# Cross attention of a decoder layer: one pass of scores with the queries in partitions, and exponentials turned by TensorE

## The chip, the cores and the metric

The kernel runs on one core of a Trainium2 chip, in one launch. The metric is the device time in microseconds, lower is better. Every time below comes from runs on the chip or from the profile of one execution.

## What is computed

A decoder layer of 4 sequences of 1024 tokens and 512 channels: a Mamba block in both directions, a cross attention over a context, and a routed attention, each added to the stream. The change is in the cross attention alone (16 heads of 32 channels, causal, with a key mask):

```python
Q = (q @ W_q.T + b_q).reshape(b, -1, NH, HD).transpose(0, 2, 1, 3)   # q = layernorm(x)
K = (k @ W_k.T + b_k)...   ; V = (v @ W_v.T + b_v)...                # k = v = ctx_1024
scores = jnp.einsum('bhqd,bhkd->bhqk', Q, K) / math.sqrt(HD)
scores = jnp.where(causal, -jnp.inf, scores)
scores = jnp.where(padding_mask[:, None, None, :], -jnp.inf, scores)
attn = jax.nn.softmax(scores, axis=-1)
out = jnp.einsum('bhqk,bhkd->bhqd', attn, V)
out = out.transpose(0, 2, 1, 3).reshape(b, -1, H) @ W_o.T + b_o
```

## The kernel before

`cross_attention` handles the 4 batches one after the other. Its engines run in order, each its own list of steps; `body` and `order` write one common order out by hand, every engine takes the steps that it has a part in, and semaphores join them.

A batch first turns the normalized x and the context by TensorE (`src`, 16 steps) and projects them (`kq`, 16 steps of 12 matmuls; `v`, 8 steps of 12). The q and k rows go to HBM in a high and a low part and come back by `load` into one tile per head, with the parts stacked in 96 partitions, so that one fp32r matmul makes an accurate product. Heads go in 4 groups of 4 (g = 0 to 3, hh = 0 to 3); a sequence has 8 tiles of 128 queries or keys (NT).

Softmax needs each row's maximum first. So the scores are made twice:

- Pass 1 (`pass1`, L1781 and L1782, step `p1`): for query tile i, queries in partitions, keys 0 to 128(i+1) in the free dimension, into one of two PSUM tiles of two banks (`s1`). DVE reduces it to a maximum (L1708), which frees the tile. The last matmul adds the causal triangle.
- `rows`/`maxima` (step `max`): the maxima of a group are turned to rows (L1789), copied by ACT with a minus sign (L1617) and sent by 4 DMAs to partition 97 of the q tiles (L1623).
- Pass 2 (`pass2`, L1799 and L1802, step `p2`): the scores again, now with keys in partitions and up to 512 queries in the free dimension, in two PSUM banks (`gen`); the row of maxima is one more row of the product. ACT takes the exponential into SBUF (L1610). There are NP = 12 such blocks for a head.
- `weigh` (L1815, step `av`): for each block the 4 heads' matmuls write 32 rows each of one bank, once with the values as weights (the output) and once with ones (the sums of the exponentials).
- `norm` and `part`: ACT copies output and sums (L1632, L1633), DVE takes 4 reciprocals of 128x128 (L1714), POOL multiplies (L1559), a DMA moves the result to oT (L1520).

Pass 1 of the next group stands spread between the blocks of pass 2 of this one. Pass 1 of group 0 runs ahead, with two `v` or `kq` steps between its tiles. `output` (L1827, step `o`) multiplies by W_o, 4 of its 8 steps inside the last group's last blocks, 4 after it.

## Time and profile before

| | us |
|---|---|
| runs, median of 3 | 4962.91 (4958.37 to 4964.97) |
| the profiled execution, its own time | 4957.13 |
| its span | 4955.4 |
| cross attention (first to last instruction) | 2350 to about 3990 |
| second batch, first score (L1781) to the end of its last weighing (L1815) | 2847.1 to 3150.7 |

The span is the time between the first and the last recorded instruction of the core. Busy time of an engine is a sum over stages with different limits; a matmul's duration contains its latency, so two that follow each other overlap in the record, and what one costs is read from start to start. A batch of the cross attention takes 401 to 404 us from its first score to that of the next (2443.9, 2847.1).

### The profile page before, as it was taken

Reading aid. Unit: us, or ns where it says so; the run is one execution under the profiler, and the core shown is the slowest. Engines: PE = TensorE matmul, PEld = TensorE weight load, DVE = VectorE, ACT = ScalarE, POOL = GpSimd, SP = SyncE. Lnnn points to the kernel's source line nnn. Section 1 sums busy time; section 2 is a strip of 40 time slices with the busy share of each in tenths; the row PEclk is TensorE's granted clock in tenths of the full one; section 3 lists DMA queues with packets and bytes.
Section 4 is the critical chain, followed back from the end, with each engine's and each line's share of the span. In section 5 each row is a group of like instructions: output and inputs, shape, how many; then the busy total and the mean of one; then the engine's idle time right before and its main releaser. Section 6 shows DMA issues by size and latency. Waiting matters only on the chain. (4 is left out here: it accounts for less than half of the span.)

```text
span 4955.4 us, 62809 instructions
## 1 busy us (share of the span) xinstructions
PE 4350.5 (88%) x22936; PEld 2991.9 (60%) x23000; DVE 3101.4 (63%) x6572; ACT 1484.8 (30%) x2991; POOL 1044.2 (21%) x631
## 2 busy tenths in 40 slices
PE   7999999996899899896689779779888869999999
PEld 5666666764666666664544444454364447877777
DVE  5877887774788888886543345244244356666664
ACT  3333333332333333332134124214214411111111
POOL 1333333341344445445000000100100000000000
PEclk8999999997999999998888989888898879999999
DMA  2011110102111111101421321331132130100000
GB/s 97 34 35 37 37 38 23 37 19 91 37 40 34 42 46 39 46 33 35 145 81 35 118 83 48 107 93 54 54 114 75 41 102 26 35 26 26 30 26 22
DMA packets 146922, 265.55 MB, mean 54 GB/s; under 512 B 27188, under 2 KB 33336, under 8 KB 146616
## 3 DMA queue, kind: packets, MB, share of 16 engines
q1 hardware_dynamic: 144568, 261.27, 16.0%
q8 instruction: 184, 3.01, 0.3%
q14 instruction: 122, 1.00, 0.1%
q10 hardware_dynamic: 2048, 0.27, 0.0%
HBM read 164.58 MB, written 88.08 MB: 51 GB/s over the span
## 5 line engine op out<-in xcount | busy, mean ns | idle before, releaser
L1708 DVE TENSOR_REDUCE xa_mx<-xa_s 128x1 f32<-128x1024 f32 (+7 forms) x512 | 371.2, 746 | 340.6 <-PE xa_s L1782 333.0
L1610 ACT ACTIVATE xa_src<-xa_gen 128x512 f32<-128x512 f32 (+3 forms) x768 | 357.2, 491 | 542.5 <-PE xa_gen L1802 394.5
L1799 PE MATMUL xa_gen<-xa_qa,xa_ka 98*128 98x512 f32 (+3 forms) x768 | 347.9, 482 | 85.1 <-ACT xa_src L1610 53.5
L72 PE MATMUL ff_wb<-ff_w_hi,ff_st_hi 128*128 128x512 f32 x768 | 325.2, 423 | 17.5 <-DVE ff_parts L2295 11.5
L1559 POOL TENSOR_TENSOR xa_kq<-xa_kq 128x512 f32<-128x512 f32 x32 | 40.7, 1271 | 1369.6 <-DVE xa_kq L1714 1369.6
L1781 PE MATMUL xa_s<-xa_ka,xa_qa 97*128 97x512 f32 (+3 forms) x768 | 254.6, 397 | 79.4 <-DVE xa_mx L1708 55.7
L1799 PEld LDWEIGHTS xa_gen<-xa_qa,xa_ka 98*128 98x128 f32 x768 | 165.5, 218 | 250.6 <-issue 120.7
L73 PE MATMUL ff_wb<-ff_w_hi,ff_st_lo 128*128 128x512 f32 x768 | 312.1, 406 | 0.0
L74 PE MATMUL ff_wb<-ff_w_lo,ff_st_hi 128*128 128x512 f32 x768 | 310.5, 404 | 0.0
L837 DVE SCALAR_TENSOR_TENSOR mb_cv<-mb_xc,mb_cw,mb_cv 128x256 f32<-128x256 f32 x432 | 252.9, 622 | 35.4 <-ACT mb_xc L659 34.3
L2063 POOL TENSOR_TENSOR ff_mixed<-ff_at,ff_rw 128x1024 f32<-128x1024 f32 x32 | 61.0, 1905 | 884.4 <-DVE ff_at L2323 884.4
L1122 PEld LDWEIGHTS mb_yb<-mb_xdt,mb_decay 128*128 128x128 f32 x1024 | 202.6, 203 | 73.8 <-ACT mb_yT L732 40.5
L1190 PE MATMUL mb_ib<-mb_wc,mb_yT 128*128 128x512 f32 x512 | 239.5, 612 | 1.8 <-DVE mb_y L960 1.0
L1190 PE MATMUL mf_ib<-mf_wc,mf_yT 128*128 128x512 f32 x512 | 236.2, 605 | 1.8 <-DVE mf_y L960 1.0
L1122 PEld LDWEIGHTS mf_yb<-mf_xdt,mf_decay 128*128 128x128 f32 x1024 | 193.5, 194 | 70.2 <-ACT mf_yT L732 39.8
L2295 DVE TENSOR_TENSOR ff_parts<-ff_wb,ff_rw 128x512 f32<-128x512 f32 x192 | 132.3, 689 | 156.7 <-PE ff_wb L74 156.3
L837 DVE SCALAR_TENSOR_TENSOR mf_cv<-mf_xc,mf_cw,mf_cv 128x256 f32<-128x256 f32 x432 | 191.4, 480 | 46.4 <-ACT mf_xc L659 45.3
L1781 PEld LDWEIGHTS xa_s<-xa_ka,xa_qa 97*128 97x128 f32 x768 | 148.9, 207 | 101.0 <-DVE xa_mx L1708 57.4
L1122 PE MATMUL mb_yb<-mb_xdt,mb_decay 128*128 128x64 f32 x1024 | 179.7, 261 | 30.7 <-ACT mb_yT L732 30.5
L1714 DVE RECIPROCAL xa_kq<-xa_kq 128x128 f32<-128x128 f32 x128 | 114.4, 925 | 137.5 <-ACT xa_kq L1633 137.5
L1122 PE MATMUL mf_yb<-mf_xdt,mf_decay 128*128 128x64 f32 x1024 | 173.5, 254 | 30.1 <-ACT mf_yT L732 29.9
L1815 PE MATMUL xa_acc<-xa_src,xa_vv 128*32 128x512 f32 (+3 forms) x1536 | 193.0, 579 | 0.0
(513 smaller groups left out, 11342.2 us busy)
## 6 DMA issues: line engine op xcount, KB each, us to landing
xa_qa<-xa_q_dram SPq DMA_DIRECT2D x384, 64.0 KB, 2.0
xa_ka<-xa_k_dram SPq DMA_DIRECT2D x384, 64.0 KB, 2.0
xa_q_dram<-xa_kq SPq DMA_DIRECT2D x32, 512.0 KB, 2.8
...
```

The source lines that it names most:

```text
L72: nc.tensor.matmul(out, w_hi, x_hi, start=first, stop=False)
L73: nc.tensor.matmul(out, w_lo, x_hi, start=False, stop=False)
L74: return nc.tensor.matmul(out, w_hi, x_lo, start=False, stop=last)
L837: last = v_.scalar_tensor_tensor(cv[:, m, :], xc[:, m, o:o + GN], cw[:, m, j:j + 1], cv[:, m, :], ALU.mult, ALU.add)
L1122: last = mm(yb["y", c, h // 8][:, h % 8 * HP:(h % 8 + 1) * HP], decay[:, (NQ * c + q) % ER, h % Q4, :], xdt[:, c % 2, h * HP:(h + 1) * HP] ...
L1190: last = mm(ps[:], yT[:, k, :], wc[:, k, :], start=k == 0, stop=k == KI - 1)
L1610: a_.activation(pe_x[:, s % 2, hh, 0:w], gen["p2", g, s, hh][:, 0:w], ACT.Exp, scale=XSCALE)\
L1708: v_.tensor_reduce(mx[:, g % 2, i, hh:hh + 1], s1[g, hh, i][:, 0:(i + 1) * P], AX.X, ALU.max)\
L1781: mm(ps[:, a:b], qa[s][0:ROW_MAX, i * P:(i + 1) * P], ka[s][0:ROW_MAX, a:b], start=True, stop=b < n)
L1799: last = mm(ps[:, 0:n], ka[sl][0:ROW_MAX + 1, j * P:(j + 1) * P], qa[sl][0:ROW_MAX + 1, a:a + n], start=True, stop=not diagonal)
L1815: last = mm(ps[hh * XD:(hh + 1) * XD, c:c + n], ones[:] if ones_ else vv[:, j, g * HG + hh, :], pe_x[:, s % 2, hh, 0:n], start=j == 0, sto ...
L2295: v_.tensor_tensor(parts[:, j * EH:(j + 1) * EH, :], wb["w", n, c][:].rearrange("p (e d) -> p e d", e=EH), bcast(rw[:, r, t, j * EH:(j + 1 ...
```

## The change

The scores are made once. A step is now one query tile i of one group g, 32 of them in a batch (`TILES`), and the row's minimum of the negated scores, the exponential and its sum are all taken from the same PSUM tile:

- W_q and b_q are scaled by -1/sqrt(32), and mask and causal triangle change sign. `score` makes negated scores with queries in partitions, in `s1`; the tile is now free only after the exponential (`p_ready`), not after the reduction.
- `minima` (DVE) reduces to a column; `exps` (ACT) computes exp(min - s) into SBUF (`pq`, one buffer per head) with the column as bias, and its accumulation gives the sum of the row (`sums`).
- `turn` (TensorE) turns each 128x128 block of exponentials by an identity, 1 to 4 blocks to a bank of `gen` (`packs`); banks with even number are copied to SBUF (`pT`, one buffer) by ACT, odd ones (`by_vector`) by DVE.
- `weigh` multiplies one 128-query tile: 4(i+1) matmuls of 128 columns for the 4 heads. The matmuls with ones are gone.
- After query tiles 3 and 7, DVE takes the reciprocals of 128x16 sums (`recip`), TensorE spreads them over channels and queries with 16 matmuls against the identity (`spread`), and DVE copies them out and multiplies (`scaled`). POOL has no part left in it.
- Pass 2, `max` and its DMAs, the copies of L1632 and L1633, and 8 of 16 memsets at the start are gone. Four of the eight k tiles now lie in `st_hi`, so the loads of group 1 wait until all projections are done; they stand at tile 6 of group 0. Two of the four `o` steps inside the last group move behind it.

```diff
+def packs(i):
+
+    if i == 0:
+        return [[(hh, 0) for hh in range(HG)]]
+    if i == 1:
+        return [[(hh, j) for hh in (a, a + 1) for j in range(2)] for a in (0, 2)]
     out = []
+    for hh in range(HG):
+        for a in range(0, i + 1, QT):
+            out.append([(hh, j) for j in range(a, min(i + 1, a + QT))])
...
+    def score_at(g, i, hh):
+        return (g * NT + i) * HG + hh
...
+    def by_vector(i, k):
+
+        return k % 2 == 1 or i == 0
...
+        ka = [sb(f"ka{i}", [P, S], F32R) for i in range(HG)] + [st_hi[:, k, :] for k in range(KD)]
+        maskf = sb("rows", [P, S], F32R)[XD:XD + 1, :]
+        pT = sb("pT", [P, max(len(p) for p in PACK), BANK])
...
+        pq = src[:].rearrange("p (h r) n -> p h (r n)", r=2)
+        mn = sb("mn", [P, 2, HG])
+        sums, rs = sb("sums", [P, NQB, QT, HG]), sb("rs", [P, NQB, QT, HG])
+        os = [res] + [kq[:, 0].bitcast(F32)] * (NHG - 1)
...
+            scale = []
+            for n in range(len(TILES) + 1):
+                now, last = TILES[n] if n < len(TILES) else None, TILES[n - 1] if n else None
+
+                def turns(hh):
+                    if last:
+                        for k, pack in enumerate(PACK[last[1]]):
+                            if pack[-1][0] == hh:
+                                yield "turn", (*last, k)
+
+                def one(what, hh):
+                    if now:
+                        yield what, (*now, hh)
+
+                if scale:
+                    yield "scale", scale.pop()
+                yield from turns(0)
+                yield from turns(1)
+                yield from one("score", 0)
+                yield from turns(2)
+                yield from one("exp", 0)
+                yield from one("score", 1)
+                yield from turns(3)
+                yield from one("exp", 1)
+                yield from one("score", 2)
+                for _ in range(2):
+                    if todo and n > 0:
+                        yield todo.pop(0)
+                done = last and last[1] % QT == QT - 1
+                if done:
+                    yield "recip", (last[0], last[1] // QT)
+                if last:
+                    yield "av", last
+                if done:
+                    yield "spread", (last[0], last[1] // QT)
+                    scale.append((last[0], last[1] // QT))
+                yield from one("exp", 2)
+                yield from one("score", 3)
+                yield from one("exp", 3)
+                if now and now[1] == NT - 1 and now[0] + 2 < NHG:
+                    yield from loads(now[0] + 2)
+                if not todo and n == 6:
+                    yield from loads(1)
+                if now and now[0] == NHG - 1 and now[1] > QT + 1:
+                    yield "o", now[1] - QT - 2
+            yield "scale", scale.pop()
+            yield "o", QT - 2
+            yield "o", QT - 1
...
+            if what == "score":
+                s1 += [(n, p_ready, score_at(*n))]
+            if what == "turn":
+                gen += [(("turn", *n), ptv_ready if by_vector(*n[1:]) else pta_ready, taken_at(*n))]
+            if what == "av" and n[1] % QT == 0:
+                acc += [(("o", n[0], n[1] // QT), head_ready, NQB * n[0] + n[1] // QT)]
+            if what == "spread":
+                gen += [(("spread", *n), head_ready, NQB * n[0] + n[1])]
...
+                        if g == 1:
+                            sp.wait_ge(kq_full.sem, kq_full.at(it, 4 * NHG - 1))
+                            sp.wait_ge(v_full.sem, v_full.at(it, NT - 1))
...
+                def exps(g, i, hh):
+                    n, w = score_at(g, i, hh), (i + 1) * P
                     if n == 0:
                         act.wait_ge(srcT_full.sem, srcT_full.at(it, 2 * NT - 1))
+                    act.wait_ge(mx_ready.sem, mx_ready.at(it, n))
+                    if n >= HG:
+                        a, b = divmod(g * NT + i - 1, NT)
+                        k = max(k for k, pack in enumerate(PACK[b]) if any(h == hh for h, _ in pack))
+                        act.wait_ge(turn_full.sem, turn_full.at(it, turn_at(a, b, k)))
+                    act.wait_ge(rs_ready.sem, rs_ready.at(it, NQB * (g - 1) + i // QT))
+                    a_.activation(pq[:, hh, 0:w], s1[g, i, hh][:, 0:w], ACT.Exp, scale=-1.0, bias=mn[:, i % 2, hh:hh + 1],
+                                  accum_out=sums[:, i // QT, i % QT, hh:hh + 1]).then_inc(p_ready.sem, 1)
+
+                def turned(g, i, k):
+                    if by_vector(i, k):
+                        return
+                    w = len(PACK[i][k]) * P
+                    act.wait_ge(turn_full.sem, turn_full.at(it, turn_at(g, i, k)))
+                    act.wait_ge(av_full.sem, av_full.at(it, g * NT + i - 1))
+                    a_.activation(pT[:, k, 0:w], gen["turn", g, i, k][:, 0:w], ACT.Copy).then_inc(pta_ready.sem, 1)
...
+            for t in qa:
+                last = v_.memset(t[ROW_MASK:ROW_MASK + 1, :].bitcast(F32), 1.0)
...
+                def minima(g, i, hh):
+                    n = score_at(g, i, hh)
                     dve.wait_ge(s1_full.sem, s1_full.at(it, n))
+                    dve.wait_ge(p_ready.sem, p_ready.at(it, n - 2 * HG))
+                    v_.tensor_reduce(mn[:, i % 2, hh:hh + 1], s1[g, i, hh][:, 0:(i + 1) * P], AX.X, ALU.min).then_inc(mx_ready.sem, 1)
+
+                def turned(g, i, k):
+                    if not by_vector(i, k):
+                        return
+                    w = len(PACK[i][k]) * P
+                    dve.wait_ge(turn_full.sem, turn_full.at(it, turn_at(g, i, k)))
+                    dve.wait_ge(av_full.sem, av_full.at(it, g * NT + i - 1))
+                    v_.tensor_copy(pT[:, k, 0:w], gen["turn", g, i, k][:, 0:w]).then_inc(ptv_ready.sem, 1)
+
+                def recip(g, b):
+                    dve.wait_ge(p_ready.sem, p_ready.at(it, score_at(g, QT * (b + 1) - 1, HG - 1)))
+                    dve.wait_ge(bc_full.sem, bc_full.at(it, NQB * (g - 1) + b))
+                    v_.reciprocal(rs[:, b].rearrange("p t h -> p (t h)"), sums[:, b].rearrange("p t h -> p (t h)")).then_inc(rs_ready.sem, 1)
+
+                def scaled(g, b):
+                    dve.wait_ge(bc_full.sem, bc_full.at(it, NQB * g + b))
+                    dve.wait_ge(av_full.sem, av_full.at(it, g * NT + QT * (b + 1) - 1))
+                    dve.wait_ge(o_moved[b].sem, o_moved[b].at(it, g - 1))
+                    if g == 0:
+                        dve.wait_ge(stored[b].sem, stored[b].at(it, -1))
+                    if g == 1:
+                        dve.wait_ge(kq_stored[0].sem, kq_stored[0].at(it, 2 * NHG - 1))
+                    v_.tensor_copy(os[g][:, b, :], gen["spread", g, b][:]).then_inc(sp_ready.sem, 1)
+                    dve.wait_ge(sp_ready.sem, sp_ready.at(it, NQB * g + b))
+                    v_.tensor_tensor(os[g][:, b, :], acc["o", g, b][:], os[g][:, b, :], ALU.mult).then_inc(head_ready.sem, 1)
...
+                def score(g, i, hh):
                     h = g * HG + hh
                     s = h % SLOTS
                     if i == 0:
                         pe.wait_ge(front_loaded[s].sem, front_loaded[s].at(it, 6 * (h // SLOTS) + 6))
                     if i == QT:
                         pe.wait_ge(back_loaded[s].sem, back_loaded[s].at(it, 6 * (h // SLOTS) + 5))
+                    ps = s1.open(pe, it, (g, i, hh))
...
+                def turn(g, i, k):
+                    pe.wait_ge(p_ready.sem, p_ready.at(it, score_at(g, i, PACK[i][k][-1][0])))
+                    ps = gen.open(pe, it, ("turn", g, i, k))
+                    for n, (hh, j) in enumerate(PACK[i][k]):
+                        last = tr(ps[:, n * P:(n + 1) * P], pq[:, hh, j * P:(j + 1) * P], ident[:])
+                    last.then_inc(turn_full.sem, 1)
+
+                def weigh(g, i):
+                    for v in (False, True):
+                        mine = [k for k in range(len(PACK[i])) if by_vector(i, k) == v]
+                        if mine:
+                            done = ptv_ready if v else pta_ready
+                            pe.wait_ge(done.sem, done.at(it, taken_at(g, i, mine[-1])))
+                    pe.wait_ge(v_ready.sem, v_ready.at(it, max(i, 0) if g == 0 else NT - 1))
+                    b, c = i // QT, i % QT * P
+                    ps = acc.open(pe, it, ("o", g, b)) if c == 0 else acc["o", g, b]
+                    at = {block: (k, n * P) for k, pack in enumerate(PACK[i]) for n, block in enumerate(pack)}
+                    for j in range(i + 1):
                         for hh in range(HG):
+                            k, a = at[hh, j]
+                            last = mm(ps[hh * XD:(hh + 1) * XD, c:c + P], vv[:, j, g * HG + hh, :], pT[:, k, a:a + P],
+                                      start=j == 0, stop=j == i, skip_group_check=True)
                     last.then_inc(av_full.sem, 1)
+
+                def spread(g, b):
+                    pe.wait_ge(rs_ready.sem, rs_ready.at(it, NQB * g + b))
+                    ps = gen.open(pe, it, ("spread", g, b))
+                    for t in range(QT):
+                        for hh in range(HG):
+                            last = mm(ps[hh * XD:(hh + 1) * XD, t * P:(t + 1) * P], rs[:, b, t, hh:hh + 1].broadcast_to([P, XD]), ident[:],
+                                      start=True, stop=True, skip_group_check=True)
+                    last.then_inc(bc_full.sem, 1)
```

The order of the work. TensorE before, one block of 512 queries in group 0 with keys in partitions (xa_gen), with pass 1 of the next group between (xa_s) and its weighing:

```order
L1799 MATMUL xa_gen<-xa_qa,xa_ka 128x512
L1802 MATMUL xa_gen<-xa_later_k,xa_ident_b 128x128
L1781 MATMUL xa_s<-xa_ka,xa_qa 128x256
L1782 MATMUL xa_s<-xa_later_q,xa_ident_b 128x128
L1781 MATMUL xa_s<-xa_ka,xa_qa 128x256
L1782 MATMUL xa_s<-xa_later_q,xa_ident_b 128x128
L1815 MATMUL xa_acc<-xa_src,xa_vv 32x128 x4
L1815 MATMUL xa_acc<-xa_src,xa_ones 32x128 x4
```

Each row is one matmul or a run of equal ones; the block's scores, two scores of pass 1, and four matmuls each for values and ones.

TensorE now, tile 7 of group 1: turns of tile 6 are xa_gen<-xa_ident,xa_src (7 blocks for each of 4 heads), scores xa_s, weighing xa_acc:

```order
L1799 MATMUL xa_gen<-xa_ident,xa_src 128x128 x14
L1792 MATMUL xa_s<-xa_st,xa_qa 128x512 x2
L1793 MATMUL xa_s<-xa_later_q,xa_ident_b 128x128
L1799 MATMUL xa_gen<-xa_ident,xa_src 128x128 x7
L1792 MATMUL xa_s<-xa_st,xa_qa 128x512 x2
L1793 MATMUL xa_s<-xa_later_q,xa_ident_b 128x128
L1799 MATMUL xa_gen<-xa_ident,xa_src 128x128 x7
L1792 MATMUL xa_s<-xa_st,xa_qa 128x512 x2
L1793 MATMUL xa_s<-xa_later_q,xa_ident_b 128x128
L1815 MATMUL xa_acc<-xa_pT,xa_vv 32x128 x28
L1792 MATMUL xa_s<-xa_st,xa_qa 128x512 x2
L1793 MATMUL xa_s<-xa_later_q,xa_ident_b 128x128
```

The scores of four heads now stand one at a time between the turns, and the last of them stands behind the weighing.

DVE in such a tile (of group 3; behind its first rows the same in every group): copies of turned blocks and the reductions to minima:

```order
L1708 COPY xa_pT<-xa_gen 128x384 x2
L1700 TENSOR_REDUCE xa_mn<-xa_s 128x1
L1708 COPY xa_pT<-xa_gen 128x384
L1700 TENSOR_REDUCE xa_mn<-xa_s 128x1
L1708 COPY xa_pT<-xa_gen 128x384
L1700 TENSOR_REDUCE xa_mn<-xa_s 128x1 x2
```

ACT in the same kind of tile (row one begins with copies for heads 0, 1 and 2 of the tile before):

```order
L1625 ACTIVATE xa_pT<-xa_gen 128x512 x3
L1616 ACTIVATE xa_src,xa_sums<-xa_s,xa_mn 128x1024
L1625 ACTIVATE xa_pT<-xa_gen 128x512
L1616 ACTIVATE xa_src,xa_sums<-xa_s,xa_mn 128x1024 x3
```

On both engines the copies that TensorE's next turn waits for stand in the same queue as the reduction and the exponential that its next score waits for.

SP, the loads of group 1: the last stores of k, the first result's move, which waits for all projections, then the loads:

```order
L1501 DMA xa_k_dram<-xa_kq 128x2x512 x4
L1527 DMA xa_st<-xa_res 128x512
L1501 DMA xa_k_dram<-xa_kq 128x2x512 x2
L1518 DMA xa_qa<-xa_q_dram 32x512 x3
L1518 DMA xa_st<-xa_k_dram 32x512 x3
L1520 DMA xa_st<-xa_rows 1x16x64
```

## Rows read from the trace of the kernel before

**Rows 1.** Page, part 1: busy time of the engines
```profile
PE 4350.5 (88%) x22936; PEld 2991.9 (60%) x23000; DVE 3101.4 (63%) x6572; ACT 1484.8 (30%) x2991; POOL 1044.2 (21%) x631
```
**Rows 2.** Waits of PE, second batch, scores to last weighing: total, times, longest
```profile
PE xa_s L1781 <- DVE xa_mx L1708: 14.6, 14, 2.0
PE xa_gen L1799 <- ACT xa_src L1610: 14.3, 19, 2.5
PE xa_s L1781 <- DMA xa_ka<-xa_rows: 6.2, 2, 3.8
```
**Rows 3.** Stretches: busy us (instructions) by engine, then clock, DMA share, GB/s
```profile
2847.12:3150.74 303.62, 257.89 (x1593) 136.35 (x1591) 124.96 (x171) 104.05 (x220) 13.96 (x11) 0.90 0.22 63
```
**Rows 4.** Timeline of PE: scores and weighing at full clock; start, duration, instruction
```profile
2576.60 0.30 PE L1781 MATMUL xa_s<-xa_ka,xa_qa 97*128 97x128 f32 x1
...
2576.83 0.30 PE L1781 MATMUL xa_s<-xa_ka,xa_qa 97*128 97x128 f32 x1
...
2577.99 0.42 PE L1815 MATMUL xa_acc<-xa_src,xa_vv 128*32 128x128 f32 x8
2578.23 0.40 PE L1815 MATMUL xa_acc<-xa_src,xa_ones 128*32 128x128 f32 x8
2578.56 0.45 PE L1799 MATMUL xa_gen<-xa_qa,xa_ka 98*128 98x384 f32 x1
```
**Rows 5.** Timeline of PE, second batch: widest score of the first group
```profile
2857.00 0.70 PE L1781 MATMUL xa_s<-xa_ka,xa_qa 97*128 97x512 f32 x2
2857.54 0.23 PE L1782 MATMUL xa_s<-xa_later_q,xa_ident_b 128*128 128x128 bf16 x1
```
**Rows 6.** Timeline of PE: eight turns of 128x128 at full clock (last layer)
```profile
4515.77 1.04 PE L2417 MATMUL ff_tb<-ff_ident,ff_mixed 128*128 128x128 f32 x8
4516.56 0.48 PE L72 MATMUL ff_wb<-ff_w_hi,ff_st_hi 128*128 128x512 f32 x1
```
**Rows 7.** Timeline of PE: the same turns in the first batch, low clock
```profile
2387.65 1.94 PE L1742 MATMUL xa_s<-xa_ident,xa_src 128*128 128x128 f32 x8 [0.65 <-DVE xa_st L1665]
```
**Rows 8.** Groups by shape on DVE and ACT: busy us, mean ns of one
```profile
L1610 ACT ACTIVATE xa_src<-xa_gen 128x512 f32<-128x512 f32 x384 | 217.5, 598 | 233.5 <-PE xa_gen L1802 118.7 <-PE xa_gen L1799 106.2
...
L1708 DVE TENSOR_REDUCE xa_mx<-xa_s 128x1 f32<-128x1024 f32 x64 | 77.9, 1222 | 50.8 <-PE xa_s L1782 49.8
...
L1708 DVE TENSOR_REDUCE xa_mx<-xa_s 128x1 f32<-128x128 f32 x64 | 17.4, 287 | 174.6 <-PE xa_s L1782 174.2
...
L1647 DVE MEMSET xa_qa<- 2x1024 f32 x8 | 7.3, 912 | 1.4 <-issue 1.4
```
**Rows 9.** Other layers: copy out of PSUM, reading of an accumulator, min/median/max ns
```profile
L970 DVE COPY mf_state<-mf_dec x4: 684/685/685, 129.5 to 922.7; 128x512 f32<-128x512 f32 x4
...
L2085 ACT ACTIVATION_READ_ACCUMULATOR ff_squares<-ff_xs x32: 185/188/205, 4005.6 to 4825.0; 128x1 f32 x32
```
**Rows 10.** Groups by shape, last layer: the exponential with a bias, widest
```profile
L2111 ACT ACTIVATE ff_pt<-ff_s,ff_nm 128x1024 f32<-128x1024 f32 x4 | 4.5, 1116 | 26.1 <-DVE ff_nm L2315 26.1
```
**Rows 11.** Timeline of DVE: two 0.69 us instructions back to back
```profile
2789.06 1.29 DVE L1665 TENSOR_TENSOR xa_st<-xa_s,xa_st 128x512 fp32r<-128x512 f32 x2 [0.84 <-ACT xa_st L1590]
```
**Rows 12.** Timeline of DVE: two value tiles in a row
```profile
2841.79 0.69 DVE L1700 TENSOR_TENSOR xa_vv<-xa_gen,xa_bvr 128x512 f32<-128x512 f32 x1 [2.11 <-PE xa_gen L74]
2844.59 0.69 DVE L1700 TENSOR_TENSOR xa_vv<-xa_gen,xa_bvr 128x512 f32<-128x512 f32 x1 [2.11 <-PE xa_gen L74]
```
**Rows 13.** Timeline of SP: loads of the second batch's first group
```profile
2860.19 0.50 SPq L1513 DMA_DIRECT2D xa_ka<-xa_rows  x1
```
**Rows 14.** Stretches with PE busy under 7 of 8 us
```profile
2564.00:2572.00 8.00, 5.50 (x29) 2.74 (x28) 0.00 (x0) 1.98 (x6) 0.00 (x0) 0.61 0.01 2
...
2676.00:2684.00 8.00, 5.18 (x38) 2.49 (x37) 2.01 (x2) 2.98 (x7) 0.00 (x0) 1.00 0.01 2
...
2748.00:2756.00 8.00, 6.08 (x46) 2.83 (x46) 1.25 (x2) 1.83 (x5) 0.00 (x0) 1.00 0.27 99
```
**Rows 15.** Stretch of turns alone, first batch, columns as in rows 3
```profile
2381.00:2391.00 10.00, 5.82 (x24) 4.43 (x24) 6.07 (x9) 4.36 (x7) 0.00 (x0) 0.50 0.79 281
```

250 lines of the change are left out of this document (52 added, 198 removed).

## The prediction

> **What bounds the kernel now.** The page's first part [rows 1] says that TensorE is busy for 88% of the span, but a matmul's duration holds its latency, so I read what things cost from start to start. The change touches only the cross attention. From a batch's first score (2847.1) to the end of its last weighing (3150.7) pass 303.6 us; TensorE is busy for 258 of them, DVE for 125, ACT for 104, and the granted clock is 0.90 [rows 3]. The waits of TensorE there are short: 14.6 us for the maxima in 14 waits, 14.3 us for exponentials in 19, 6.2 us for the loads of k [rows 2]. So this stage is bounded by TensorE's work and its clock, and DVE and ACT have room on average. Work taken from TensorE is worth its time only if the new order keeps it as busy.
>
> **What TensorE gains.** At the full clock (2.4 GHz) a 128-wide score with its triangle takes 0.23 us to the next start [rows 4], a 1024-wide one 0.54 + 0.04 = 0.58 us [rows 5]; eight tiles of a head come to about 3.2 us, a group of 4 heads to 12.9. The weighing of 128 queries by 128 keys for 4 heads takes 0.24 us with the values, and 0.24 to 0.33 with the ones, whose end shows in the next start [rows 4]. Before, a group costs 12.9 (pass 1), about 13.5 (pass 2, the same columns), 36 x 0.24 = 8.6 twice, and 0.9 for the turned maxima: 44.5 us. After, it costs 12.9, 8.6, two spreads of 16 small matmuls (no row; four weighings of four heads are 4 x 0.24 to 4 x 0.33, I take 1.0, being the same shape), and 144 turns. Eight turns take 0.79 us [rows 6], which is 0.10 each; with a small allowance for the starts at each bank's wait I take 0.107, so 15.4 us. Sum: 38.9. TensorE saves 5.6 us in a group, 22 in a batch, 90 in the kernel, if it never waits more than now.
>
> **What ACT and DVE get.** The exponential of 1024 columns takes 1.12 us [rows 10], and with accumulation a read of the accumulator follows, 0.19 [rows 9]: 1.31. Narrower ones go down by 0.107 per 128 columns to 0.37 + 0.19. A copy of a bank is 0.60 on ACT [rows 8] and 0.685 on DVE [rows 9]; narrower copies on DVE have no row here: I take the reduction of the same width, 0.29 for 128 columns [rows 8], about 0.41 and 0.55 for 256 and 384 (they cannot be under the 0.18 of tiny DVE copies; nothing suggests more than 0.685). Per group ACT then has 32 exponentials (29.8 us) and 21 copies (12.3): 42. DVE has 32 reductions (23.9), 22 copies (11.6), two scalings of 1.4 and reciprocals: 39. TensorE has 39. Three engines now carry nearly the same, in a loop through two score tiles, two turn banks, and one buffer each for pq and pT. So the group is set by the loop and not by a sum.
>
> **The loop, laid out for tile 7.** Time 0 is the end of TensorE's last score of tile 6. I start each instruction when the one before it on its engine and the one that it waits for are done, with 0.2 us from TensorE to another engine and 0.05 otherwise (as between the starts in the timeline). DVE reduces that score until 1.3; ACT, after it, its exponential until 2.55, and only then copies the first turned bank, until 3.15. TensorE has turned two banks by 0.75 and stands until 3.2, since both turn banks are full. Its next two turns end at 3.95, DVE's copy at 4.7, score 0's minimum at 6.0, the next copy at 6.55, score 1's minimum at 7.75, the last copy at 8.3. The weighing (7 x 0.23) ends at 9.95 and the last score at 10.6. TensorE's own work in it is 28 turns, 4 scores and the weighing, 7 us. Every tile laid out so: 10.9 (tile 0, with the turns of tile 7 and a spread), 3.9, 4.0, 5.5, 7.6 (spread), 8.6, 9.3, 10.6, together 60.3. Back to back, two instructions of 0.69 take 1.29 [rows 11], so about 30 neighbours on this path save 0.08 each: 57.8 us a group, against 38.9 of TensorE's work.
>
> **The batch at full clock.** Four groups 231.2 (with the last tile's turns and weighing). The first tile waits for its loads: heads are loaded one after the other, the fourth head's mask row is issued at 2860.2 [rows 13] and lands 2 us later, while the first score starts at 2847.1; before, head 0's eight tiles and projections filled that time, now all four heads are wanted at once: 15.4 us for a tile. Ten value and key steps of 2.8 us [rows 12] stand between score 2 and the weighing, where nothing else can use TensorE: 28. Two `o` steps overlap the wait after a tile's last score but for 1.2 each: 2.4. The other two run behind the weighing while the last result is scaled and moved, where TensorE waits for that move before: nothing, and without that cover 6.3. Sum: 276.8 us, against 303.6 at clock 0.90.
>
> The loads of group 1 (52 DMAs at about 0.45 us an issue, 23 us) begin when the projections end in tile 5, and tiles 6 and 7 are 20 us long; later heads are wanted later still, so I charge nothing; if they were late, up to 5 us a batch. POOL's multiplication and the 4 DMAs of the maxima leave SP, ACT and POOL with less, off the path but for a wait of some 5 us a batch before group 0, which is in the 303.6.
>
> **The clock.** At 1.2 GHz TensorE's own work doubles to 78 us a group and is the bound; projections are 5.1 us each, so the batch would be 312 + 15.4 + 51 + 5 = 383.4. With a share f of the time at the low level a batch costs 276.8 + 106.6 f. The break-even, with 1.8 us a batch for the setup below, lies at f = 0.27, a mean clock of 0.87. TensorE will stand idle for about 2 us at a stretch in each of the tiles 4 to 7 and 0. In eight stretches of the first batch where it was busy under 7 of 8 us, the clock was 0.57 to 1.00, 0.81 in the mean [rows 14], of which the first, one between and the last stand there. I take f = 0.37: 316.2 us, 12.6 more than before, 50.5 for four batches.
>
> The turns bring a doubt of their own. In a stretch of 10 us of turns alone with TensorE busy for 5.8 us the clock was 0.50 throughout [rows 15], and eight turns took 1.94 us there [rows 7]. The Trainium skill, TensorE: Matmul & The Clock Gate, Part 4: PE-mode transpose, states that transposes do not count as busy for the clock in the way that matmuls do; by that rule the 15.4 us of turns in a group would not hold the clock up, and f would be near 1. The trace agrees in that stretch, but in other stretches with turns the clock stayed high, and it can show neither alone.
>
> **Setup.** 8 memsets of 0.91 us fewer on DVE ahead of the first statistics [rows 8]: -7.3 us, once.
>
> **Sum.** 4957.1 (the profiled execution's own time, 5.8 us under the median of the runs) + 50.5 - 7.3 = 5000.3. Forecast: 5000 us, slower by 0.9%. What a measurement of this kernel can tell from no change is 0.2%, 10 us.
>
> **Rivals.**
> 1. The clock holds as before (0.90 or better). For it: before, TensorE waits too, and the mean is 0.90; the projection steps keep it up. Against: idle time per tile is larger. f = 0.2 gives 298.1 us a batch, 4 x -5.5 - 7.3 = -29: 4928. At 0.95 it is 4886, at full clock 4843. It decides for faster from f under 0.27. Chance 0.27.
> 2. The engines run ahead of each other more than my layout allows, since a step such as a short tile's exponential fills a gap that I counted, and a group costs what ACT has, 42 us. Then a batch is about 214 and the kernel 4590. Against: score tiles are held until the exponential ends, and the copy stands behind it in ACT's queue. Chance 0.04.
> 3. The clock stays at 1.2 GHz, because half of TensorE's instructions in it are turns: 4 x 79.8 - 7.3 = +312: 5269. Chance 0.11.
>
> **How the numbers follow.** The forecast has 0.58, its own range 4948 to 5130: f from 0.25 to 0.5 gives 4950 to 5056, and unknown prices add: weighing groups at 0.33 instead of 0.24 give 3.2 us a group, 52 in all; late loads 20; `o` without cover 25; my layout may be 3% off either way, 30. From rival 1 the range takes what lies above 4870, from rival 3 what lies below 5160. Faster by over 0.2%: rivals 1 and 2 and a little of the forecast's low end, 0.34. Same: 0.08. Slower: 0.58.
>
> **What would show it.** Right: in a group, tiles 4 to 7 take 8 to 12 us each, TensorE waits for ACT's copy (xa_pT) once in each for about 2 us, the first tile of a batch lasts about 15 us and waits for loads, and first score to last weighing takes 310 to 325 us at a clock near 0.8. Wrong: TensorE's waits for copies and exponentials under 8 us a group, or a granted clock above 0.87 there; a stretch at 0.5 would be rival 3. The statistics of the first batch should start 7 us sooner.

## The result and the profile after

| | us |
|---|---|
| changed kernel, median of 8 runs | 4946.45 (4941.94 to 4955.88) |
| kernel before, same chip, median of 8 runs | 4964.86 (4958.37 to 4974.06) |
| ratio | 0.9961, 95% interval 0.9950 to 0.9972 |
| profiled execution after, its span | 4942.9 (before 4955.4) |

Faster by 0.4%, where I forecast slower by 0.9%; the interval of the ratio leaves out 1. The page after, first part (busy time) and the granted clock in 40 slices:

```profile
span 4942.9 us, 72319 instructions
...
PE 4265.0 (86%) x26456; PEld 3148.5 (64%) x26456; DVE 3215.5 (65%) x6884; ACT 1666.5 (34%) x3487; POOL 1003.8 (20%) x597
...
PEclk9999999997999999999698989888989889999999
```

The four batches of the stage, first score to the end of the last weighing. Columns as in [rows 3]: length, busy time of PE, PEld, DVE, ACT and POOL, granted clock, DMA share, GB/s. Before:

```profile
2443.90:2754.30 310.40, 266.00 (x1593) 139.87 (x1592) 125.16 (x171) 104.62 (x220) 13.92 (x11) 0.87 0.21 62
2847.10:3150.80 303.70, 257.97 (x1593) 136.35 (x1591) 125.02 (x171) 104.05 (x220) 13.96 (x11) 0.90 0.22 63
3246.00:3563.90 317.90, 276.47 (x1593) 145.58 (x1592) 125.63 (x171) 105.19 (x220) 13.94 (x11) 0.84 0.20 60
3659.30:3962.60 303.30, 259.74 (x1593) 137.62 (x1591) 125.09 (x171) 104.12 (x220) 13.93 (x11) 0.90 0.22 63
```

After:

```profile
2448.80:2752.20 303.40, 232.93 (x2418) 175.35 (x2420) 157.18 (x251) 151.07 (x346) 3.80 (x3) 0.90 0.21 61
2848.40:3151.50 303.10, 232.47 (x2417) 175.94 (x2419) 157.34 (x251) 150.91 (x346) 3.80 (x3) 0.90 0.21 61
3247.80:3558.60 310.80, 237.61 (x2417) 180.93 (x2419) 156.94 (x251) 151.15 (x346) 3.79 (x3) 0.88 0.20 59
3653.50:3957.40 303.90, 233.84 (x2418) 176.18 (x2420) 157.18 (x251) 151.06 (x346) 3.79 (x3) 0.89 0.20 61
```

The reader is to see two things. TensorE lost 31 us of busy time a batch (265.0 to 234.2 in the mean), and the batch became only 3.5 us shorter (308.8 to 305.3). And the clock stood at 0.8925 in the mean, not at the 0.81 of [rows 14]. Where the freed time went is in the waits of TensorE in the second batch (total, times, longest), to be held against [rows 2]:

```profile
PE xa_gen L1799 <- ACT xa_pT L1625: 28.0, 20, 2.3
PE xa_s L1792 <- DMA xa_ka<-xa_rows: 13.9, 3, 6.1
PE xa_s L1792 <- ACT xa_src L1616: 12.3, 23, 0.9
PE xa_gen L1799 <- DVE xa_kq L1725: 5.7, 3, 1.9
```

The first is the wait that the layout had foreseen. The timeline of the second batch between tiles 6 and 7 of group 1 (start, duration, instruction; in brackets the idle time before it and its releaser), with TensorE's first turns of tile 6 and what ACT does meanwhile:

```profile
2998.20 0.93 PE L1799 MATMUL xa_gen<-xa_ident,xa_src 128*128 128x128 f32 x7
...
2998.40 1.09 DVE L1700 TENSOR_REDUCE xa_mn<-xa_s 128x1 f32<-128x896 f32 x1 [1.03 <-PE xa_s L1793]
...
2999.53 1.01 ACT L1616 ACTIVATE xa_src<-xa_s,xa_mn 128x896 f32<-128x896 f32 x1 [1.02 <-DVE xa_mn L1700]
...
3000.52 0.59 ACT L1625 ACTIVATE xa_pT<-xa_gen 128x512 f32<-128x512 f32 x1
...
3001.26 0.95 PE L1799 MATMUL xa_gen<-xa_ident,xa_src 128*128 128x128 f32 x7 [2.12 <-ACT xa_pT L1625]
```

Two banks are turned by 2999.1, and ACT stands idle for 1.02 us with a full bank before it: its next instruction in order is exponential 3, which waits for the minimum. TensorE goes on only after ACT's copy behind that, and has stood for 2.12 us.

### The profile page after: what moved, and what is told of

It reads as the page before. It is cut to its first block and busy times, and to the rows that moved or that the text cites. A ratio compares the mean times of both kernels' runs of the same rounds, so it can differ in the third digit from the quotient of the medians.

```text
span 4942.9 us, 72319 instructions
## 1 busy us (share of the span) xinstructions
PE 4265.0 (86%) x26456; PEld 3148.5 (64%) x26456; DVE 3215.5 (65%) x6884; ACT 1666.5 (34%) x3487; POOL 1003.8 (20%) x597
## 5 line engine op out<-in xcount | busy, mean ns | idle before, releaser
L1700 DVE TENSOR_REDUCE xa_mn<-xa_s 128x1 f32<-128x896 f32 (+7 forms) x512 | 385.9, 756 | 290.3 <-PE xa_s L1793 278.7
L1799 PE MATMUL xa_gen<-xa_ident,xa_src 128*128 128x128 f32 x2304 | 381.8, 305 | 156.3 <-ACT xa_pT L1625 112.4
L1616 ACT ACTIVATE xa_src<-xa_s,xa_mn 128x896 f32<-128x896 f32 (+7 forms) x512 | 378.0, 740 | 397.4 <-DVE xa_mn L1700 395.1
L1799 PEld LDWEIGHTS xa_gen<-xa_ident,xa_src 128*128 128x128 f32 x2304 | 286.7, 158 | 194.5 <-ACT xa_src L1616 154.0
L1563 POOL TENSOR_TENSOR xa_res<-xa_res,xa_bor 128x512 f32<-128x512 f32 x32 | 40.5, 1270 | 1584.0 <-DMA xa_res<-after_mamba_dram 1584.0
L1708 DVE COPY xa_pT<-xa_gen 128x512 f32<-128x512 f32 (+3 forms) x352 | 186.3, 529 | 170.5 <-PE xa_gen L1799 167.2
L837 DVE SCALAR_TENSOR_TENSOR mb_cv<-mb_xc,mb_cw,mb_cv 128x256 f32<-128x256 f32 x432 | 248.9, 612 | 35.5 <-ACT mb_xc L659 34.3
L1625 ACT ACTIVATE xa_pT<-xa_gen 128x512 f32<-128x512 f32 x336 | 196.2, 584 | 189.2 <-PE xa_gen L1799 189.1
L1792 PE MATMUL xa_s<-xa_ka,xa_qa 97*128 97x512 f32 (+3 forms) x384 | 149.2, 447 | 80.2 <-DMA xa_ka<-xa_rows 55.4
L1122 PE MATMUL mf_yb<-mf_xdt,mf_decay 128*128 128x64 f32 x1024 | 172.2, 252 | 29.8 <-ACT mf_yT L732 29.6
L72 PEld LDWEIGHTS ff_wb<-ff_w_hi,ff_st_hi 128*128 128x128 f32 x768 | 147.9, 193 | 52.1 <-DVE ff_w_lo L2173 18.3
```

The costliest lines, as they stand in the source:

```text
L72: nc.tensor.matmul(out, w_hi, x_hi, start=first, stop=False)
L837: last = v_.scalar_tensor_tensor(cv[:, m, :], xc[:, m, o:o + GN], cw[:, m, j:j + 1], cv[:, m, :], ALU.mult, ALU.add)
L1122: last = mm(yb["y", c, h // 8][:, h % 8 * HP:(h % 8 + 1) * HP], decay[:, (NQ * c + q) % ER, h % Q4, :], xdt[:, c % 2, h * HP:(h + 1) * HP] ...
L1616: a_.activation(pq[:, hh, 0:w], s1[g, i, hh][:, 0:w], ACT.Exp, scale=-1.0, bias=mn[:, i % 2, hh:hh + 1], accum_out=sums[:, i // QT, i % QT ...
L1625: a_.activation(pT[:, k, 0:w], gen["turn", g, i, k][:, 0:w], ACT.Copy).then_inc(pta_ready.sem, 1)
L1700: v_.tensor_reduce(mn[:, i % 2, hh:hh + 1], s1[g, i, hh][:, 0:(i + 1) * P], AX.X, ALU.min).then_inc(mx_ready.sem, 1)
```

## The experiments

Ratios are to the kernel before on the same chip. Differences to the changed kernel are differences of ratios (its own is 0.9961), times 4965 us. Two theories: **A**, the loop between the engines sets the stage; **B**, TensorE's work at the granted clock does.

**1. The first bank copied ahead of exponential 3.**

```diff
-                def turns(hh):
+                def turns(hh, tile=last):
...
-                if scale:
-                    yield "scale", scale.pop()
-                yield from turns(0)
...
                 yield from one("score", 3)
+                if now and scale:
+                    yield "scale", scale.pop()
+                yield from turns(0, now)
                 yield from one("exp", 3)
```

> The changed kernel with the first turned bank copied by ACT ahead of the fourth exponential instead of behind it; TensorE's own order and work are as they were. Theory A (the loop sets the cross attention: TensorE stands until ACT has copied the first bank behind exponential 3; 112 us of TensorE's waits in the stage are for the release of that bank): these waits of up to 2.3 us go from tiles 4 to 7 and 0, about 1.5 to 2 us in each of some 64 tiles, -60 to -120 us, unless the fourth exponential, now 0.6 us later, is waited for by the next score instead (then at least -20). Theory B (the sum of TensorE's instructions at the granted clock is still the bound, and the waits are only where it happens to rest): within 10 us of the changed kernel.

4841.92 us, ratio 0.9757 (0.9731 to 0.9783): 101 us under the changed kernel. TensorE's work is the same, and so is its order, except that two `o` steps a batch now stand behind the first turns of the tile instead of ahead of them. TensorE's waits in the whole stage of the changed kernel:

```profile
PE xa_gen L1799 <- ACT xa_pT L1625: 112.4, 83, 2.3
PE xa_s L1792 <- DMA xa_ka<-xa_rows: 55.4, 12, 6.1
PE xa_s L1792 <- ACT xa_src L1616: 49.6, 92, 0.9
```

and with this edit:

```profile
PE xa_s L1792 <- DMA xa_ka<-xa_rows: 54.9, 12, 6.2
PE xa_s L1792 <- ACT xa_src L1616: 39.6, 76, 0.9
PE xa_gen L1799 <- ACT xa_pT L1625: 26.1, 67, 0.6
```

86 us of these waits for the copy are gone and 10 for exponentials; about 10 come back as waits of the weighing and of `o` for a copy. The four batches are 100 us shorter in their profiles: all waits of TensorE in them fell by 90 us, and its busy time, for the same instructions, by 14. The clock is a little higher, 0.91, 0.90, 0.91 and 0.91 against 0.8925 in the mean, and the smaller part is its doing. In its timeline ACT fills the gap with the copy:

```profile
2967.75 0.60 ACT L1625 ACTIVATE xa_pT<-xa_gen 128x512 f32<-128x512 f32 x1 [0.34 <-PE xa_gen L1799]
...
2968.44 1.01 ACT L1616 ACTIVATE xa_src<-xa_s,xa_mn 128x896 f32<-128x896 f32 x1
...
2968.49 1.03 PE L1799 MATMUL xa_gen<-xa_ident,xa_src 128*128 128x128 f32 x7 [0.45 <-ACT xa_pT L1625]
```

Theory A.

**2. Front halves loaded first.**

```diff
-            yield from loads(0)
+            for half in range(2):
+                for h in range(HG):
+                    yield "load", (h, "q", half)
+                    yield "load", (h, "k", half)
```

> The changed kernel with group 0's loads in another order: the front halves of all four heads of q and k first, then the back halves. Theory A says the first tile of a batch lasts 15 us because heads are loaded one after the other and the fourth is wanted at once (TensorE waits 1.9, 5.9 and 6.1 us for loads in the second batch): these 13.9 us fall to about 6, so -6 to -8 us a batch, -25 to -30 us in all. If it is hidden behind the projections that wait for the queue anyway: within 5 us of the changed kernel.

4925.85 us, ratio 0.9931 (0.9906 to 0.9956): 15 us less by the ratios, 24 by the spans of the profiled executions (4942.9, 4918.6). TensorE's wait for loads fell from 55.4 to 23.2 us. So a good part of the first tile's 15 us came from there. By the runs the gain is about half of the 25 to 30 us that I expected, by the spans just short of it; the interval (12 us either way) allows both.

**3. Every turn twice** (into the same place).

```diff
-                    for n, (hh, j) in enumerate(PACK[i][k]):
+                    for n, (hh, j) in list(enumerate(PACK[i][k])) * 2:
```

> The changed kernel with every turn of a block issued twice into the same place, which adds 144 x 4 x 4 = 2304 turns of 0.107 us to TensorE, 247 us at full clock and 265 at 0.93. Theory A: the added work lies partly in TensorE's waits for ACT's copies, so the stage grows by only a third to two thirds of it, +80 to +165 us, with the granted clock no lower than 0.92. Theory B (TensorE's sum is the bound): +250 to +280 us. If turns don't hold the clock (Trainium skill, TensorE: Matmul & The Clock Gate, Part 4), the mean clock of the stage falls under 0.85 and the time grows by over 300 us.

5022.05 us, ratio 1.0116 (1.0087 to 1.0145): +77 us for 247 us of added work. Of the 170 us that did not show, about half came out of TensorE's waits: all of them in the four batches fell by 89 us (those for the copy from 112.4 to 56.1, for exponentials from 49.6 to 29.6). The rest goes with the clock, which went up to 0.97, 0.95, 0.96 and 0.97 in the four batches: TensorE's busy time rose by 160 us and not by 247. TensorE's sum was not the bound, and more turns did not cost clock.

**4. The kernel before without most of the ones.**

```diff
-                    for ps, ones_ in ((po, False), (pz, True)):
+                    for ps, ones_ in ((po, False), (pz, True))[0:2 if s == 0 or s == LAST[0] + 1 else 1]:
```

> The kernel before, without most of the matmuls with ones: only the first block of each bank keeps them, so that 32 of 36 in each group are left out and the sums are incomplete. TensorE loses 4 x 4 x 32 x 0.24 to 0.33 us, 123 to 169 us at full clock. If TensorE's sum bounded the kernel before, as my prediction took it: -120 to -170 us, and all of what the changed kernel takes from TensorE would have been worth its time in the old order. If the old loop was already bound by other waits (maxima, exponentials): less than -60 us.

4873.70 us, ratio 0.9819 (0.9794 to 0.9844): -90 us, between the two expectations. The kernel before was bounded by TensorE for the most part, but not fully. Its clock fell to 0.85 and 0.86 in the batches, from 0.878 in the mean; that this ate the rest of the gain is an inference.

**5. Turns alone.** Issued 400 times in batch 0, and 400 narrow scores in batch 1, both behind a wait for loads.

```diff
-                    for n, (hh, j) in enumerate(PACK[i][k]):
+                    for n, (hh, j) in list(enumerate(PACK[i][k])) * (100 if (it, g, i) == (0, 0, 0) else 1):
...
+                    for _ in range(400 if (it, g, i, hh) == (1, 0, 0, 3) else 0):
+                        mm(ps[:, 0:P], qa[s][0:ROW_MASK + 1, 0:P], ka[s][0:ROW_MASK + 1, 0:P], start=True, stop=True)
```

> The changed kernel with two blocks of pure TensorE work, each back to back and behind one wait: in batch 0, group 0, tile 0 the turn step of 4 blocks is issued 100 times over (400 turns), and in batch 1, ahead of the fourth score of the first tile, 400 extra scores of 97x128 by 128 columns. Asked is the granted clock in each block, from its start on. If turns hold the clock up as matmuls do: 1.00 in the second half of both blocks, and a turn's start-to-start 0.107 us or less. If turns don't count (Trainium skill, TensorE: Matmul & The Clock Gate, Part 4): 0.50 all through the turns, with 0.2 us and more from turn to turn, and 1.00 in the later part of the scores.

The block of turns runs from 2468.6 to 2515, that of scores from 2920.4 to 3005.8. Stretches, columns as before:

```profile
2472.00:2474.00 2.00, 2.00 (x12) 2.00 (x11) 0.00 (x0) 0.00 (x0) 0.00 (x0) 0.50 0.00 0
2474.00:2480.00 6.00, 6.00 (x56) 6.00 (x55) 0.00 (x0) 0.00 (x0) 0.00 (x0) 0.98 0.01 3
...
2490.00:2500.00 10.00, 10.00 (x94) 10.00 (x93) 0.00 (x0) 0.00 (x0) 0.00 (x0) 1.00 0.00 0
...
2970.00:2990.00 20.00, 20.00 (x95) 20.00 (x96) 0.00 (x0) 0.00 (x0) 0.00 (x0) 0.50 0.00 1
```

94 turns in 10 us are 0.106 each at the high level (2.4 GHz), as taken. The turns raised the clock; the scores, with TensorE busy all the time, left it at the low level (1.2 GHz) for 85 us. The Trainium skill, TensorE: Matmul & The Clock Gate, Part 4: PE-mode transpose, says that the clock does not engage for turns; this trace disagrees, with 1.00 in 2490 to 2500 of turns alone. The expectation for the scores fell with it.

**6. Sums accumulated in batch 0 alone.**

```diff
+                    sum_ = {} if it else {"accum_out": sums[:, i // QT, i % QT, hh:hh + 1]}
...
-                                  accum_out=sums[:, i // QT, i % QT, hh:hh + 1]).then_inc(p_ready.sem, 1)
+                    a_.activation(pq[:, hh, 0:w], s1[g, i, hh][:, 0:w], ACT.Exp, scale=-1.0, bias=mn[:, i % 2, hh:hh + 1], **sum_)
```

> The changed kernel, with the sums accumulated by the exponentials of batch 0 alone: batches 1 to 3 leave their sums out and divide by those of batch 0. 384 reads of the accumulator by ACT, 0.19 us each, 73 us of ACT's time, are gone. By my layout one exponential of the four of a tile lies on the path of the stalled tiles: 3 batches x 32 tiles x 0.19 = 18 us faster than the changed kernel, range 10 to 40. If all four lie on the path: 73. If ACT isn't on the path at all: under 5.

4925.39 us, ratio 0.9921 (0.9894 to 0.9947): -20 us, within the expected range. That is what one of four reads on the path would give, but the run does not separate it from the clock: the three batches without sums were 2.9, 10.0 and 9.2 us shorter than in the changed kernel, and read 0.90, 0.91 and 0.93, where the changed kernel has 0.90, 0.88 and 0.89. In the one pair at the same clock the gain is 2.9 us, where I expected 6.

**7. Both edits (1 and 2).**

> Both edits together: the first turned bank copied ahead of the fourth exponential, and the front halves of group 0 loaded first. The waits that they take away are in different tiles (4 to 7 and 0 of later groups; the first tile of a batch), so the gains should add: 104 + 20 = 124 us under the changed kernel, 4815 to 4830 us, ratio to the kernel before about 0.972. If the earlier start only moves the wait to the next resource: 4840.

4814.90 us, ratio 0.9699 (0.9672 to 0.9726). 130 us under the changed kernel, where the two runs sum to 116: they add, within what the intervals (some 13 us each) can tell.

**8. The same, with all four `o` steps inside the last group.**

```diff
-                    yield "o", now[1] - QT - 2
+                    yield "o", 2 * (now[1] - QT - 2)
+                    yield "o", 2 * (now[1] - QT - 2) + 1
```

> The same two edits, and o steps 2 and 3 back inside the last group (two each behind tiles 6 and 7, as in the kernel before), so that the statistics of the next batch start ahead of them. The stretch from a batch's last weighing to the next batch's first turn was 34.5, 34.5 and 34.0 us in the changed kernel and 31.1, 33.6 and 31.3 before, +7 us in all. If the two steps behind the weighing cause that: 4 to 12 us faster than with the two edits alone. If they only change places with a wait: within 5 us.

4823.93 us, ratio 0.9719 (0.9696 to 0.9742): no gain over 7. But the `o` steps do account for the time between the batches. From the last weighing to the next batch's first turn pass 34.4, 34.5 and 34.3 us in run 7, and 27.9, 28.5 and 27.8 here, 6.5 us less each. The batches themselves are longer by about as much: 1115.5 us for the four, against 1093.7. So two `o` steps cost 5 to 7 us a batch on either side of the last weighing, and nothing that these runs can tell is gained by the choice.

**9. Four kinds of block behind a wait.** 400 each ahead of the fourth score of a batch's first tile.

```diff
+                    for _ in range(400 if (g, i, hh) == (0, 0, 3) else 0):
+                        if it == 0:
+                            mm(ps[:, 0:BANK], qa[s][0:ROW_MASK + 1, 0:P], ka[s][0:ROW_MASK + 1, 0:BANK], start=True, stop=True)
+                        if it == 1:
+                            mm(ps[:, 0:P], w_hi[1][:, 0, 0:P], w_hi[2][:, 0, 0:P], start=True, stop=True)
+                        if it == 2:
+                            tr(ps[:, 0:P], ident[:], ident[:])
+                        if it == 3:
+                            mm(ps[:, 0:P], ident_b[:], later_q[:], start=True, stop=True)
```

> The changed kernel with 400 extra TensorE instructions ahead of the fourth score of each batch's first tile, all behind a stretch in which TensorE stood at 0.50: batch 0 scores of 97 rows by 512 columns instead of 128; batch 1 fp32r products of 128 rows by 128 columns; batch 2 turns of the identity; batch 3 bf16 products of 128 by 128. Turns had raised the clock to 1.00 in about 6 us, and 97-row scores of 128 columns had left it at 0.50 for 85 us. If the shape of the score (few columns to each load of weights) holds it down: block 0 at 1.00, block 1 at 0.50. If the 97 rows do: block 0 at 0.50, block 1 at 1.00. If it is fp32r with few columns against other types: block 1 at 0.50, blocks 2 and 3 at 1.00.

The inner stretch of each block, in that order:

```profile
2482.00:2557.00 75.00, 75.00 (x333) 62.12 (x332) 0.00 (x0) 0.00 (x0) 0.00 (x0) 1.00 0.00 0
2970.50:3049.00 78.50, 78.50 (x370) 78.50 (x369) 0.00 (x0) 0.00 (x0) 0.00 (x0) 0.50 0.00 1
...
3460.00:3499.00 39.00, 39.00 (x359) 39.00 (x358) 0.00 (x0) 0.00 (x0) 0.00 (x0) 1.00 0.01 1
3904.00:3922.00 18.00, 18.00 (x326) 18.00 (x324) 0.00 (x0) 0.00 (x0) 0.00 (x0) 1.00 0.01 2
```

The 97 rows are not it: 97 rows by 512 columns ran at 1.00, fp32r with 128 rows by 128 columns at 0.50. Turns and bf16 of 128 columns ran at 1.00. Of the kinds tried, only fp32r with 128 columns stayed at the low level. Each block is a single one, in one profile.

**10. The first copy made twice.**

```diff
+                    if k == 0:
+                        step(a_.activation(pT[:, k, 0:w], gen["turn", g, i, k][:, 0:w], ACT.Copy))
```

> The changed kernel with ACT's copy of each tile's first bank made twice, the second behind the first (112 extra copies of about 0.6 us and a semaphore, 0.65 to 0.8 us each), so that TensorE stands longer in each tile with the same work of its own. If the loop through this copy sets the time: +50 to +90 us over the changed kernel. If it doesn't: under +15. And the step of my prediction that the clock falls where TensorE idles more (0.81 in stretches busy for under 7 of 8 us) would bring the stage's clock from 0.89 to 0.85 or less; if idle of this size doesn't move it: 0.87 to 0.91.

5028.27 us, ratio 1.0113 (1.0087 to 1.0139): +75 us, 0.67 for each of the 112 copies; the loop again. The clock answers in part:

```profile
2456.70:2778.90 322.20, 238.03 (x2417) 179.68 (x2420) 156.76 (x251) 166.15 (x374) 3.80 (x3) 0.89 0.20 57
2876.60:3207.20 330.60, 251.32 (x2417) 191.33 (x2419) 158.62 (x251) 167.12 (x374) 3.79 (x3) 0.83 0.19 56
```

The other two batches read 0.89 and 0.83 as well, so 0.86 in the mean against 0.8925, between the two expectations. One profile could be chance, but the granted clock of the whole program says the same over all executions: 0.921 to 0.929 in the four of this run, 0.932 to 0.936 in the eight of the changed kernel. More idle time goes with a lower clock, but by less than I had taken for the change itself.

**11. Blocks where the clock is high**, in tile 4 of group 1: narrow scores (batch 0), turns (batch 1), weighing (batch 2).

```diff
+                    for _ in range(400 if (it, g, i, hh) == (0, 1, 4, 2) else 0):
+                        mm(ps[:, 0:P], qa[s][0:ROW_MASK + 1, 0:P], ka[s][0:ROW_MASK + 1, 0:P], start=True, stop=True)
...
-                    for n, (hh, j) in enumerate(PACK[i][k]):
+                    for n, (hh, j) in list(enumerate(PACK[i][k])) * (100 if (it, g, i, k) == (1, 1, 4, 0) else 1):
...
-                    for j in range(i + 1):
+                    for j in list(range(i + 1)) * (20 if (it, g, i) == (2, 1, 4) else 1):
```

> The changed kernel with three blocks of pure TensorE work where the clock stood at or near 1.00, in tile 4 of group 1: batch 0, 400 extra fp32r scores of 97x128 by 128 columns; batch 1, the first bank's turns 100 times over (400); batch 2, the weighing 20 times over (400 matmuls, four row groups side by side). If narrow fp32r products not only fail to raise the clock but let it fall: 0.50 for the larger part of the first block although TensorE is busy all through, and 1.00 in the second; the third, of the same kind as the stage's weighing, is open: 1.00 if weighing holds the clock, 0.50 if it is one of the causes of the stage's dips. If a clock once granted stays while TensorE is busy: 1.00 in all three.

```profile
2565.00:2575.00 10.00, 7.00 (x68) 5.16 (x67) 6.69 (x11) 6.68 (x19) 0.00 (x0) 1.00 0.50 134
...
2577.00:2579.00 2.00, 2.00 (x11) 2.00 (x11) 0.00 (x0) 0.00 (x0) 0.00 (x0) 0.50 0.35 132
...
2590.00:2659.00 69.00, 69.00 (x325) 69.00 (x325) 0.00 (x0) 0.00 (x0) 0.00 (x0) 0.50 0.00 1
...
3069.90:3080.00 10.10, 10.10 (x96) 10.10 (x95) 2.11 (x3) 0.89 (x2) 0.00 (x0) 1.00 0.08 29
...
3510.90:3520.00 9.10, 9.10 (x334) 9.03 (x336) 0.96 (x1) 1.67 (x4) 0.00 (x0) 1.00 0.02 5
```

Ahead of the first block TensorE was busy for 7 of 10 us and the clock was 1.00; under narrow fp32r scores, busy throughout, it fell to 0.50 and stayed there. Turns and weighing ran at 1.00.

**12. The spread's bank free after the copy**, on top of 7.

```diff
-                gen += [(("spread", *n), head_ready, NQB * n[0] + n[1])]
+                gen += [(("spread", *n), sp_ready, NQB * n[0] + n[1])]
```

> The kernel with both edits (copy ahead of exponential 3, front halves first), and the bank of the spread counted free after DVE's copy of it instead of after the multiplication behind the copy. TensorE waits 30 us for that multiplication in 16 waits of 1.9 us in the stage; it ends 0.71 us behind the copy. If the bank is all that is waited for: 16 x 0.71 = 11 us faster than with the two edits, ratio to the kernel before about 0.968. If the wait only moves to ACT's or DVE's copies behind it: under 4 us.

4787.99 us, ratio 0.9642 (0.9616 to 0.9668), 28 us under 7 and the fastest of all: 3.2% under the changed kernel, 3.6% under the kernel before. Its first batch:

```profile
2448.80:2713.70 264.90, 224.94 (x2417) 166.20 (x2419) 155.63 (x251) 150.76 (x346) 3.79 (x3) 0.95 0.24 70
```

11 us were expected from the shorter waits. TensorE's 16 waits for the scaled result did fall, from 30.2 to 18.5 us in all; 12 of the 16 stand in this pair of lines, first in run 7, then here:

```profile
PE xa_gen L1802 <- DVE xa_kq L1728: 22.6, 12, 1.9
...
PE xa_gen L1802 <- DVE xa_kq L1726: 13.9, 12, 1.2
```

But most of that time only moved: all waits of TensorE in the four batches went from 152.9 to 149.3 us. The four batches are 38 us shorter, and 33 us of that are TensorE's busy time for the same instructions, at a higher clock: 0.95, 0.95, 0.97, 0.95, against 0.92, 0.94, 0.89, 0.91 in 7. So the gain came, but not by the path that I expected. The traces tie the clock to the same waits. In run 7, 12 of the 16 waits of 1.89 us were followed within 2.2 us by a fall of the clock to 0.50; here they last 1.16 us, and none of the 16 was. In all, the clock stood at the low level for 186 us of the four batches in run 7 and for 96 us here. The stretches behind one such wait, two of run 7 and then one of run 12:

```profile
2566.90:2568.90 2.00, 1.94 (x14) 1.47 (x15) 1.08 (x3) 0.60 (x1) 0.00 (x0) 0.98 0.58 187
2568.90:2572.40 3.50, 3.50 (x30) 2.75 (x32) 2.40 (x5) 2.88 (x6) 0.00 (x0) 0.52 0.25 97
...
2567.90:2575.00 7.10, 6.45 (x74) 4.76 (x74) 5.13 (x9) 5.08 (x12) 0.00 (x0) 1.00 0.24 86
```

## Why the prediction was wrong, step by step

**The sign failed on one term, f, the share of time at the low clock.** I took 0.37, from [rows 14]. A mean clock of 0.8925 is f = 0.215, under my break-even of 0.27. At 106.6 f this is 16.5 us a batch, 66 in all, more than the whole 50.5.

The step that failed was to take the mean clock of eight stretches that hold a wait, 0.81, for the clock of a whole batch. The sample was small and did not carry that: all eight lie behind 2564 in the first batch, which itself read 0.87 as a whole. In the kernel before, the four batches have 52 stretches of 8 us with TensorE busy for 4 to 7 us, and their mean is 0.88. In the changed kernel 105 such stretches read 0.91 in the mean, the 36 busier ones 0.90, and the eight with less, all in the first tiles' waits for loads, 0.62. Group 1 of the second batch has seven such stretches in a row, of which six read 1.00; two of them:

```profile
2957.00:2965.00 8.00, 6.12 (x85) 4.31 (x75) 5.09 (x11) 3.99 (x14) 0.00 (x0) 1.00 0.46 119
...
2981.00:2989.00 8.00, 6.97 (x69) 5.51 (x70) 4.84 (x9) 5.17 (x11) 0.00 (x0) 0.79 0.09 35
```

Stretches of 8 us are too coarse to see what precedes a fall. In stretches of 0.5 us the clock of the changed kernel is low (under 0.75) for 257 of the 1221 us of the four batches, which is f = 0.21 again. 78 us of this begin in the four first tiles, which wait for loads. Behind them TensorE has 56 waits of over 1.8 us, for ACT's copy or the scaled result. At 36 of them the clock falls to the low level, from half a us ahead of the wait's end to 2 us behind it, in most cases for about 3.5 us; at 20 it doesn't, and only 9 falls stand elsewhere. The wait of 1.99 us that ends at 2927.35, and what follows it:

```profile
2925.50:2927.30 1.80, 0.00 (x0) 0.00 (x0) 0.52 (x2) 1.48 (x3) 0.00 (x0) 1.00 1.00 358
2927.40:2928.90 1.50, 1.42 (x11) 1.10 (x12) 0.61 (x2) 0.60 (x1) 0.00 (x0) 1.00 0.81 236
2928.90:2932.40 3.50, 3.50 (x16) 3.06 (x16) 2.54 (x4) 2.14 (x5) 0.00 (x0) 0.51 0.43 114
2932.40:2935.50 3.10, 3.10 (x61) 2.41 (x59) 1.86 (x3) 2.13 (x5) 0.00 (x0) 1.00 0.55 145
```

So the waits do bring the clock down, as I had thought; what I had wrong is how much of a batch this takes, 0.21 and not 0.37. Which of the waits are followed by a fall, and which are not, stays open. Narrow fp32r products alone leave the clock low or pull it down too (runs 5, 9, 11), but 36 of the 45 falls behind the first tiles stand at these waits. That the waits cause them is borne out by run 12, where shorter waits took the falls away.

**The base was a favourable batch.** 303.6 us of [rows 3] is one of the two shortest; the mean of four is 308.8. 5.2 a batch, 21 us. It was to be read from all four. From one batch's first score to that of the next pass 403.2, 398.9 and 413.3 us, more spread than the 401 to 404 that I gave above.

**The layout was right in mechanism, 6 us a batch short in size.** 305.3 less 106.6 x 0.215 leaves 282.4 us at full clock, against 276.8. How this divides between layout and clock rests on the price of 106.6 us, which no run measured; it is an estimate. Two batches of one kernel at different clocks give 122 (kernel before, 303.3 us at 0.90 and 317.9 at 0.84) and 71 (run 10, 322.2 at 0.89 and 330.6 at 0.83). The stall behind exponential 3 is there (up to 2.3 us), the first tile lasts 15 us, group 1 took 61.4 us at a clock of 0.97 against 57.8 at 1.00. Run 1 shows the stall's worth, 101 us; run 6 puts no safe price on the accumulator's read. My own bounds for "wrong" (a clock above 0.87) came true, and the waits stayed above 8 us a group, 10.1 for copies and exponentials.

**TensorE's gain was hidden.** I had 5.6 us less work a group, 22.4 a batch. In the second batch all waits of TensorE together rose from 45.2 to 68.9 us, by 23.7, and the batch became 0.6 us shorter; over the four they rose by 105 us, and the four became 14 us shorter. The gain went into waits. The prices behind the 5.6 were not measured one by one. Run 3 shows the reverse: 247 us more work cost 77.

**Setup: 7.3 us predicted, nothing came.** From the last DVE instruction of the layer in front to the first statistics pass 27.3 us before and 26.9 after. DVE is done with its memsets sooner and then waits for the mask's DMA, which the old memsets had covered:

```profile
2371.02 0.68 DVE L1664 TENSOR_SCALAR xa_rows<-xa_mask 1x1024 fp32r<-1x1024 uint8 x1 [7.91 <-DMA xa_mask<-in_mask_dram]
```

**Between the batches** 7 us more in all (34.5, 34.5, 34.0 after; 31.1, 33.6, 31.3 before), which I had costed at nothing. I had taken the two `o` steps behind the last weighing to be covered by a wait, and 6.3 us without that cover; by run 8 they lengthen this stretch by 6.5 us each time, so the cover did not come. What else became shorter there, so that only 7 us of it show, was not taken apart.

The balance, by spans: predicted +43.2; clock -66.0, base -20.8, layout +22.4, setup +7.3 and between the batches +7.0 bring it to -6.9; measured -12.5. That base and layout cancel almost wholly is luck. The other 5.6 us lie outside these terms. The largest pieces there are the unchanged layer in front, which ended 4.1 us later, and all that follows the last weighing, 7.3 us shorter.

**The rivals.** Rival 1 (the clock holds) is what happened: 4928 for f = 0.2, 4946 measured at f = 0.215. Rival 3 (turns don't hold the clock) is refuted by the stage's clock of 0.8925 and by the blocks of turns in runs 5, 9 and 11. Rival 2 (the engines run ahead) didn't come: a group took 61.4 us and more.
